# W2 chunks and token figures moved to hand-placed units, small and first loads reordered, chunk low parts all on GpSimd

### Which function is being tuned?

```python
xn = layernorm(x)                      # x: (4, 2048, 512), no scale or bias
# attention: RWKV-v4
shifted = pad(xn, ((0,0),(1,0),(0,0)))[:, :-1]
xk = mu_k*xn + (1-mu_k)*shifted        # xv, xr in the same way
r, k, v = xr @ Wr.T, xk @ Wk.T, xv @ Wv.T
att = (sigmoid(r) * wkv_v4(k, v, w, u)) @ Wo.T     # recurrence over the 2048 tokens
# feed-forward, hidden size 2048
hidden = fwht(silu(xn @ W1.T) * (xn @ W3.T))       # Walsh-Hadamard over 2048, scaled
return x + att + hidden @ W2.T
```

### What does the change do?

The rounds keep only K, V and R. The eight chunks are multiplied ahead of units 4, 8, 13, 16, 20, 24, 28 and 32 and the token figures are spread ahead of units 0, 5, 10 and 21, all on one pair of banks at a time. The high parts, folds, copies, statistics, normalising steps and sums get new places in the streams to fit. The low parts of chunks 3 to 7 move from VectorE to GpSimd, between butterfly stages of the chunk before. The vectors and the Hadamard matrix are loaded through ScalarE's queue; the first columns come in four loads, between the K weights, and chunk 0 after them. The two chunk buffers change places, so the last chunk lies in the first one.

```diff
-CHUNK_BUF = [c % 2 for c in range(W2_CHUNKS)]
+
+CHUNK_BUF = [(c + 1) % 2 for c in range(W2_CHUNKS)]
 
 
 
 K, V, R = range(3)
-ROUNDS = [("w2", 0), (0, K), ("w2", 1), (0, V), (1, K), ("w2", 2), (1, V), ("w2", 3), (2, K), ("w2", 4),
-          (2, V), ("w2", 5), (2, R), ("w2", 6), (3, K), ("w2", 7), (3, V), (3, R)]
-MIX_ROUNDS = [i for i, r in enumerate(ROUNDS) if r[0] != "w2"]
-UNITS = len(MIX_ROUNDS) * KT
+ROUNDS = [(0, K), (0, V), (1, K), (1, V), (2, K), (2, V), (2, R), (3, K), (3, V), (3, R)]
+UNITS = len(ROUNDS) * KT
 ROUND_OF = {r: i for i, r in enumerate(ROUNDS)}
-BANKS_OF = [W2_BANKS if r[0] == "w2" else KT for r in ROUNDS]
-BANKS_BEFORE = [sum(BANKS_OF[:i]) for i in range(len(ROUNDS) + 1)]
-
-COPIED_BEFORE = [sum(KT for r in ROUNDS[:i] if r[0] != "w2") for i in range(len(ROUNDS) + 1)]
 AHEAD = 4
 
 
 
+
 MIX_F = 2
-ROTATION = (4, 5, 2, 3, 6, 7)
-
-
-TOK_AT = {1: 1, 2: 8, 3: 17}
+PAIR_A, PAIR_B, PAIR_C = (4, 5), (2, 3), (6, 7)
+
+
+
+TOK_AT = (0, 5, 10, 21)
+W2_AT = (4, 8, 13, 16, 20, 24, 28, 32)
 
 
 def bank_users():
 
 
-    users, n = [ROUNDS[0], ("tok", 0)], 0
-    for r in ROUNDS[1:]:
-        users.append(r)
-        if r[0] != "w2":
-            users += [("tok", g) for g, at in TOK_AT.items() if n <= at < n + KT]
-            n += KT
-    queue, found = list(ROTATION), {}
-    for user in users:
-        k = W2_BANKS if user[0] == "w2" else 2 if user[0] == "tok" else KT
-        found[user] = queue[:k]
-        queue = queue[k:] + queue[:k]
+    found = {}
+    for n in range(UNITS):
+        rounds = PAIR_B + PAIR_C if n < 2 * KT else PAIR_C + PAIR_A
+        third = PAIR_A if n < 2 * KT else PAIR_B
+        for user, at in [(("w2", c), W2_AT[c]) for c in range(W2_CHUNKS)] + \
+                [(("tok", g), TOK_AT[g]) for g in range(GROUPS)]:
+            if at == n:
+                found[user] = third
+        if n % KT == 0:
+            found[ROUNDS[n // KT]] = rounds
...
 BANKS = bank_users()
 USERS = list(BANKS)
 
-CHUNK_AT = (-1, 0, 8, 12, 16, 20, 24, 28)
-GPSIMD_CHUNKS = 3
-
-
-FOLD_AT = tuple(MIX_ROUNDS.index(i - 1) * KT + KT - 1 for i, r in enumerate(ROUNDS) if r[0] == "w2" and i)
-PREV_AT = (19, 21, 22, 23)
+
+
+CHUNK_HI_AT = (None, 5, 10, 13, 17, 21, 25, 29)
+PREV_AT = (13, 14, 18, 19)
+SUMS_AT = (20, 24, 25, 26)
 
 
...
+            def load_first_columns(kt):
+                sp.dma_start(own_columns(0, kt), x_t[:, kt * T:kt * T + N]).then_inc(first_xt_loaded[kt], 16)
 
             def load_raw(n):
                 name, i = RAWS[n]
@@ -455,31 +448,34 @@
 
             for t in range(TT):
                 load_first_rows(t)
-            sp.dma_start(had[:, :, :], hadamard).then_inc(had_loaded, 16)
-            load_columns(0)
-            sp.dma_start(vec[:, :, :], vectors).then_inc(vec_loaded, 16)
-            sp.dma_start(on[:, :], goes_on).then_inc(vec_loaded, 16)
+            load_first_columns(0)
+            load_first_columns(1)
+            load_raw(0)
+            load_first_columns(2)
+            load_raw(1)
+            load_first_columns(3)
+            load_raw(2)
+            load_raw(3)
             load_w2(0)
-            for n in range(RAW):
-                load_raw(n)
             load_rows(1)
+            load_raw(RAW_AT[V, 0])
+            load_raw(RAW_AT[V, 1])
+            load_columns(1)
+            load_raw(RAW_AT[V, 2])
+            load_raw(RAW_AT[V, 3])
+            load_rows(2)
             load_w2(1)
-            load_columns(1)
-            for n in range(RAW, 2 * KT):
-                load_raw(n)
-            load_rows(2)
             load_columns(2)
-            for n in range(2 * KT, 3 * KT):
-                load_raw(n)
+            for kt in range(KT):
+                load_raw(RAW_AT[R, kt])
             for c in range(W2_CHUNKS):
                 if c + 2 < W2_CHUNKS:
                     load_w2(c + 2)
                 store_w2(c)
                 if c == 0:
+                    sp.dma_start(ramp[:, :], steps_left).then_inc(ramp_loaded, 16)
                     load_rows(3)
                     load_columns(3)
-                if c == 1:
-                    sp.dma_start(ramp[:, :], steps_left).then_inc(ramp_loaded, 16)
                 if c == 3:
                     load_pair(0)
...
             inverse_root(0)
-            first_chunk_lo(0)
             for kt in range(KT):
                 weight_lo((K, kt))
-            first_chunk_lo(1)
-            for kt in range(KT):
+            chunk_lo(0)
+            weight_lo((V, 0))
+            inverse_root(1)
+            for kt in range(1, KT):
                 weight_lo((V, kt))
-                if kt == 1:
-                    inverse_root(1)
-            butterflies(0)
-            inverse_root(2)
-            butterflies(1)
-            first_chunk_lo(2)
-            for kt in range(KT):
-                weight_lo((R, kt))
-            butterflies(2)
-            inverse_root(3)
-            for c in range(3, W2_CHUNKS - 1):
-                butterflies(c)
-            pair_sums(0)
-            for i in range(2):
-                weight_lo(("u", 0, i))
-            butterflies(W2_CHUNKS - 1)
+            for c in range(W2_CHUNKS):
+                butterfly(c, 1)
+                if c == 1:
+                    inverse_root(2)
+                butterfly(c, 2)
+                if c + 1 < W2_CHUNKS:
+                    chunk_lo(c + 1)
+                butterfly(c, 3)
+                if c == 2:
+                    for kt in range(KT):
+                        weight_lo((R, kt))
+                if c == 3:
+                    inverse_root(3)
+                if c == W2_CHUNKS - 2:
+                    pair_sums(0)
+                    for i in range(2):
+                        weight_lo(("u", 0, i))
             for u in (3, 1, 2):
                 for i in range(2):
...
+            def multiply_chunk(c):
+                pe.wait_ge(w2_lo, c + 1)
                 for m in range(W2_BANKS):
-                    b = BANKS[ROUNDS[i]][m]
-                    wait_bank(pe, b, ROUNDS[i])
+                    b = BANKS["w2", c][m]
+                    wait_bank(pe, b, ("w2", c))
                     tiles = slice(m * FT // W2_BANKS, (m + 1) * FT // W2_BANKS)
                     hi, lo = (w2_parts[CHUNK_BUF[c]][:, part, tiles, :].rearrange("p j c -> p (j c)")
                               for part in range(2))
                     pe.matmul(bank[b], had_r[:, :], hi, start=True, stop=False, skip_group_check=True)
                     pe.matmul(bank[b], had_r[:, :], lo, start=False, stop=True, skip_group_check=True)\
-                        .then_inc(bank_done, 1)
+                        .then_inc(w2_done, 1)
...
-            n0 = 0
             pe.wait_ge(had_loaded, 16)
-            spread_tokens(0)
-            pe.wait_ge(had_made, 1)
-            for i in range(len(ROUNDS)):
-                if i in MIX_ROUNDS:
-                    mix_round(i, n0)
-                    n0 += KT
-                else:
-                    chunk_round(i)
+            for n in range(UNITS):
+                if n in W2_AT:
+                    if n == W2_AT[0]:
+                        pe.wait_ge(had_made, 1)
+                    multiply_chunk(W2_AT.index(n))
+                if n in TOK_AT:
+                    spread_tokens(TOK_AT.index(n))
+                mix_unit(n)
...
                 if i == STRAIGHT:
 
-                    act.wait_ge(bank_done, BANKS_BEFORE[ROUND_OF[GROUPS - 1, R] + 1])
+                    wait_unit(act, UNITS - 3)
+                if i == STRAIGHT + 2:
+                    wait_unit(act, UNITS - 1)
                 if i < STRAIGHT:
...
-                        wait_w2_stored(act, W2_CHUNKS)
+                        wait_w2_stored(act, W2_CHUNKS - 1)
                     if p >= 2:
...
+            act.dma_start(vec[:, :, :], vectors).then_inc(vec_loaded, 16)
+            act.dma_start(on[:, :], goes_on).then_inc(vec_loaded, 16)
+            act.dma_start(had[:, :, :], hadamard).then_inc(had_loaded, 16)
             act.wait_ge(vec_loaded, 32)
             act.activation(exp_w[:, :], vec[:, 3, :], ACT.Exp).then_inc(exp_w_made, 1)
             act.wait_ge(had_loaded, 16)
             act.activation(had_r[:, :], had[:, 0, :], ACT.Copy).then_inc(had_made, 1)
-            chunk_hi(0)
             weight_hi((K, 0))
+            weight_hi((K, 1))
             mix_first(0)
-            weight_hi((K, 1))
-            weight_hi((K, 2))
             mix_first(1)
             mix_high(0)
+            weight_hi((K, 2))
             mix_high(1)
-            copy_odd(0)
             mix_first(2)
             weight_hi((K, 3))
             mix_high(2)
             mix_first(3)
+            chunk_hi(0)
             mix_high(3)
             mix_first(4)
             for n in range(UNITS):
@@ -893,28 +883,28 @@
                     evacuate(i)
                 if n + AHEAD < UNITS:
                     mix_high(n + AHEAD)
-                if n in FOLD_AT:
-                    copy_odd(1 + FOLD_AT.index(n))
```

(151 more changed lines are left out.)

### Where does the old version spend its time?

One profiled execution on the slowest core, in us unless ns is written; L12 is line 12 of the kernel. 1 busy time (PEld: TensorE's weight loads), 2 busy tenths in 40 slices (PEclk: granted clock), 3 DMA queues, 4 the chain that ended last, 5 costly groups with the idle time before them and its releaser, 6 DMA issues.

```text
span 465.7 us, 5327 instructions; the slowest of 8 cores (462.2 to 465.7 us)
## 1 busy us (share of the span) xinstructions
PE 405.8 (87%) x1728; PEld 328.8 (71%) x1728; DVE 380.3 (82%) x468; ACT 251.6 (54%) x412; POOL 277.4 (60%) x219
## 2 busy tenths in 40 slices
PE   2162989997979989599999998999999999987997
PEld 2132868875768867488887886887878888765885
DVE  2392596869999999559897999989899799999924
ACT  1342546755476694597469459549644827252310
POOL 1234477782627989998998998999422223141310
PEclk9655899999989999799999999999999999998999
DMA  8886249037023010532416144053859833330004
GB/s 199 259 242 163 53 101 277 30 91 180 15 77 89 19 30 0 137 90 92 145 40 178 36 146 169 14 180 90 223 194 236 296 122 112 113 127 25 0 1 180
DMA packets 40859, 55.54 MB, mean 119 GB/s; under 512 B 19072, under 2 KB 19200, under 8 KB 40832
## 3 DMA queue, kind: packets, MB, share of 16 engines
q1 hardware_dynamic: 40832, 55.20, 41.4%
HBM read 40.51 MB, written 14.68 MB: 119 GB/s over the span
## 4 chain that ended last, share of the span: by engine, by line
DVE 34%; POOL 25%; PE 15%; ACT 10%; issue 8%; DMA 5%; SPq 2%; POOLq 0%; DVEq 0%; ACTq 0%
POOL w_unit L526 7%; PE banks L615 5%; PE banks L617 4%; PE banks L616 4%; DVE hs L1188 4%; POOL w_sums L539 4%; DVE banks L1024 3%; POOL w_sums L540 3%; POOL w_sums L542 3%; DVE z L1134 3%; DVE mix L1030 3%; POOL w_sums L544 3%; DMA raw<-units 3%; DVE w_parts L993 2%; POOL w_far L526 2%
## 5 line engine op out<-in xcount | busy, mean ns | idle before, releaser
L526 POOL TENSOR_TENSOR w_down<-raw,w_down 128x512 fp32r<-128x512 f32 x20 | 31.6, 1584 | 86.0 <-ACT w_down L789 86.0
L615 PE MATMUL banks<-mix,w_kvr 128*128 128x512 f32 x160 | 66.3, 414 | 10.7 <-ACT kvr L756 5.5
L615 PE MATMUL banks<-w_down,hs 128*128 128x512 f32 x160 | 63.5, 397 | 5.6 <-DVE hs L1188 5.6
L616 PE MATMUL banks<-mix,w_kvr 128*128 128x512 f32 x160 | 65.2, 407 | 0.0
L617 PE MATMUL banks<-mix,w_kvr 128*128 128x512 f32 x160 | 64.9, 406 | 0.0
L617 PE MATMUL banks<-w_down,hs 128*128 128x512 f32 x160 | 63.3, 396 | 0.0
L616 PE MATMUL banks<-w_down,hs 128*128 128x512 f32 x160 | 62.8, 393 | 0.0
L747 ACT ACTIVATE mix<-banks 128x512 fp32r<-128x512 f32 x40 | 24.1, 602 | 52.2 <-PE banks L617 33.9
L526 POOL TENSOR_TENSOR w_unit<-w_sums,w_unit 128x512 fp32r<-128x512 f32 x32 | 46.0, 1467 | 7.3 <-ACT w_unit L789 7.3
L1030 DVE TENSOR_TENSOR mix<-banks,mix 128x512 fp32r<-128x512 f32 x40 | 27.3, 682 | 26.1 <-ACT mix L747 26.1
L615 PEld LDWEIGHTS banks<-mix,w_kvr 128*128 128x128 f32 x160 | 31.8, 199 | 20.5 <-issue 4.2
(11 more groups left out here) (124 smaller groups left out, 1031.6 us busy)
## 6 DMA issues: line engine op xcount, KB each, us to landing
raw<-units_w SPq DMA_DIRECT2D x32, 256.0 KB, 3.6
hid<-hidden_late SPq DMA_DIRECT2D x16, 512.0 KB, 5.4
w_a<-w_chunks SPq DMA_DIRECT2D x8, 512.0 KB, 3.7
w_turned<-w_c SPq DMA_DIRECT2D x8, 512.0 KB, 4.1
hidden_late<-one SPq DMA_DIRECT2D x16, 256.0 KB, 4.0
hidden_late<-hid_b SPq DMA_DIRECT2D x16, 256.0 KB, 4.3
raw<-w_turned SPq DMA_DIRECT2D x16, 256.0 KB, 3.6
raw<-units SPq DMA_DIRECT2D x12, 256.0 KB, 6.6
```

What stands on the lines that cost most here:

```text
L526: pool.tensor_tensor(to[:, 1, :], split_source(name), to[:, 0, :].bitcast(f32), ALU.subtract)\
L615: pe.matmul(to, a_hi, b_hi, start=first, stop=False, skip_group_check=True)
L616: pe.matmul(to, a_hi, b_lo, start=False, stop=False, skip_group_check=True)
```

### How long did it take before?

| what | value |
|---|---|
| time, median of 3 runs | 468.48 us (468.12 to 468.54) |
| the profiled execution | 467.47 us, span 465.7 us on the slowest core |
| TensorE busy | 405.8 us (87%) |
| VectorE busy | 380.3 us (82%) |
| GpSimd busy | 277.4 us (60%) |
| ScalarE busy | 251.6 us (54%) |
| DMA | 55.54 MB, 119 GB/s over the span |

### Did it help?

Change in run time: +3.8%.

The changed kernel took 486.15 us (median of 4 runs, 485.52 to 487.28) against 468.51 us before: a ratio of 1.0382, 95% interval 1.0357 to 1.0407. That is slower, on the other side of the forecast.

What follows compares the result with a forecast made beforehand. The prediction took the head and the rest of the mix (VectorE, TensorE and GpSimd busy) to set the time. Gains of 20 + 6 + 4 - 5 = 25 us gave 443 us, range 434 to 454 us.

Steps and rivals of the forecast that it cites:

- The head, minus 20 us by the sixth unit: Start of the kernel: unit 0 at about 17 us, the second at 21, the sixth at about 40 instead of 60.
- The wait of 10.2 us for chunk 0's low part: In the head before the change: TensorE waits 10.2 us for this part, after the first weight lands at 21.78 us.
- Six us for VectorE's lighter work: In the mix: five low parts, 8.22 us, leave VectorE; counted as 6 us saved, since it is partly idle there.
- VectorE's busy share of 106 of 120 us: Rest of the mix, 60 to 180 us: VectorE busy 106.34 of 120 us, in a stretch said to set the time.
- Four us at the turn to the up products: Swapped chunk buffers drop TensorE's 5.0 us wait for the first copy, behind the last chunk's store: 4 us saved.
- Five us for the coupling of GpSimd's later work with TensorE's end of the mix: End of the mix: GpSimd, with five more low parts, is done near 145 us; 5 us taken off the gain.
- The strongest way to the other side: In the mix: GpSimd falls behind, TensorE stops 3.5 us at each of eight chunks, 28 us; about 471 us; slower 0.05.

### Why was the prediction wrong?

The main cause, outright: TensorE takes its matmuls in order, and the eight chunk products and the token figures now stand in its stream where their inputs or their banks are not ready. In the changed kernel, in a run without a hold at 0.8125 ("at full clock" below), it stops there for 30.0 us between 30 and 200 us (10.6 + 8.4 + 6.6 + 3.0 + 1.4 us on one core). Before it stopped there for 13.2 us, 11.1 of them at token figures ahead of the second unit, which the other order of the head removes. The mix ends at 188.4 instead of 180.6 us, and the kernel takes 1.0150 times the time of before. The rest of the measured 1.0382 goes with a granted clock of 0.8125 on the profiled run's eight cores (a mean clock of 0.895 to 0.912 on four to eight cores in each of the four runs), which this kernel shows in some runs only.

The stops cost clock as well. From the start of the eighth unit (unit 7, counted from 0) to the end of the mix the kernel before takes 115.4 us and the changed one 144.0 us (medians of the cores). Of the 28.6 us between them 19 are idle time of TensorE and 9.6 are longer busy time for the same work. One core before, then the same core changed, in this stretch (length, PE busy, granted clock, DMA share, GB/s):

```profile
66.40:180.50 114.10, 103.71 (x454) 0.97 0.33 83
```

```profile
44.40:188.10 143.70, 113.91 (x458) 0.90 0.30 74
```

In it the changed kernel's TensorE was granted half clock for 27 us, in seven pieces that each follow one of the stops, where before it was 7 us. A matmul takes 0.43 us there and 0.23 us at full clock.

- **The head, minus 20 us by the sixth unit: right.** The first unit started at 18.1 us (forecast 17), the second at 23.1 (21), the sixth at 38.8 (40, against 60.9 before), all on one core. The lead was then lost: 15 us left at unit 8, 2 at unit 16. It was not lost because a lead cannot be carried: with the old loads put back the second unit started 2.8 us later and the mix ended 3.0 us later, and the kernel took 2 us more. It was lost because the stretch behind the head grew by more than the head had shrunk. Of the lead at the second unit 6 us came ahead of the first unit and 16 us between the two (20.8 us from one start to the next before, 5.1 us now), where the token figures with their 11.1 us of stops no longer stand. The wait of 10.2 us for chunk 0's low part, which the prediction put behind the landing of the first weight (21.8 us), ran beside it and ended at 22.8 us.
- **Six us for VectorE's lighter work: nothing.** With the low parts of five chunks back on VectorE the changed kernel stood at 1.0146 instead of 1.0150. In the kernel before, moving them to GpSimd alone gave 1.0028. VectorE's busy share of 106 of 120 us was not what set the pace.
- **Four us at the turn to the up products: about half.** The wait of 5.0 us for the first copy is gone; two of 2.4 us together for GpSimd's weights came in its place.
- **Five us for the coupling of GpSimd's later work with TensorE's end of the mix: the step that failed.** The stretch behind the head was to lose 5 us and lost some 29: the 21 us of lead and 8 us of lag. I had estimated it from sums of busy time. What decides is a loop, as it stands in the changed kernel at full clock before the last chunk's product (L987 and L988 are VectorE's fold, L559 and L560 butterflies, L547 the low part, L649 and L650 the product):

```profile
151.49 0.59 DVE w_b L987
152.08 0.61 DVE w_b L988
...
152.76 1.30 POOL w_a L559
154.06 2.23 POOL w_a L560
...
156.38 2.31 POOL w_b L559
158.69 1.23 POOL w_b L560
159.91 3.30 POOL w_parts L547
...
163.25 0.79 PE banks L649
164.04 0.43 PE banks L650
```

Fold of chunk 6, two butterfly stages, low part of chunk 7, product of chunk 7: 12 us, while unit 32 waits behind that product. The kernel before ran this product at 155.4 us on the same core, with the low part on VectorE and its high part one unit earlier. At other chunks the wait is for something else: chunks 2 and 5 wait 3.0 and 5.4 us for columns to be normalised out of the one bank pair, and the token figures wait for a fold out of the same pair. Chunk 1 waits 6.6 us for banks that ScalarE copies out, and the copies stand in ScalarE's stream behind a step of the mix that itself waits for columns normalised by VectorE:

```profile
52.53 0.69 ACT L726 ACTIVATE banks<-xt_prev,one_less_mu 128x512 f32<-128x512 f32 x1 [2.07 <-DVE xt_prev L1005]
53.16 2.04 ACT L742 ACTIVATE kv_prev<-banks 128x512 f32<-128x512 f32 x4
```

By the lists of banks the unit behind chunk 1 needs the third of these four copies too, so moving the chunk alone would not have freed it. From there on every round of the mix uses the same four banks; other banks for the rounds were not tried.

- **None of the three parts that were put back is to blame alone.** Low parts back on VectorE alone: 1.0146. Last token figures four units earlier alone: 1.0165 (with a new wait on GpSimd). High parts one unit earlier alone: 1.0127. The first two together: 1.0077. All three: 0.9963. The low part needs the high part and a free engine: with either one alone put back TensorE still waited 10.5 or 9.3 us for low parts, of 10.6, and with all three edits 2.3 us. Low and high parts without the token figures were not tried, so whether all three are needed stays open. The last version gains 8 us but still has no use of the head's lead. It keeps the 6.6 us at chunk 1; of the 8.4 us for normalised columns 7.2 are left, as the earlier token figures moved one such wait from chunk 5 to chunk 4; and the units wait 6.5 us for copies of banks. That these hold the rest of the lead is read from the waits; a version without them was not tried.
- **The strongest way to the other side was named and underrated.** The prediction had GpSimd fall behind, 3.5 us at each of eight chunks, 28 us in all, and 471 us, with 0.05 for slower. The chunk stops came to 25.6 us, so the size was near, but GpSimd was the last to come for only 10.6 of them; the agreement in size is in part luck. The chain of waits of the kernel before already ran through VectorE, ScalarE and GpSimd in turn, as ahead of its second unit; that was reason for a larger chance:

```profile
35.56 0.67 DVE banks L1024
36.28 0.47 issue
36.75 0.69 ACT banks L740
...
40.79 2.48 POOL w_kvr L526 x2
43.27 0.98 POOL mean_rstd L521
44.25 0.04 issue
44.29 2.08 PE banks L626 x8
```

- The Trainium skill, page "TensorE: Matmul & The Clock Gate", Part 2, says that weight loads are pulled ahead while matmuls stay in program order. For the matmuls the traces agree: unit 13, which needed no new bank, was mixed at 64.1 us, and TensorE stood 3.0 us at chunk 2 ahead of it, to 77.4 us.

### What carries over to other kernels?

An engine's early lead is worth its full size only if the stretch behind it stays as long as it was. Before counting it, look at each instruction behind it whose inputs come from a chain over other engines, and at when that chain can deliver; price the clock that such stops cost too (here 9.6 us beside 19 us of idle time). Busy shares say nothing about such a loop; its length is read step by step from the chain of waits. When two or three inputs of a stop come equally late, test the edits together as well as alone, for each alone can measure as nothing. And run a kernel again before explaining a loss whose busy time rose with the same number of instructions.

### What did the runs show that was not expected?

Cores were held at a granted clock of 0.8125 for a fixed stretch. In the profiled run of the first measurement it lasted 161.6 to 162.4 us on every one of the eight cores, began at 140 to 142 us on six of them and at 172 us on two, each time 4.0 to 5.7 us after a return from half to full clock, and ended in the midst of dense work. Two cores in the up products, where the work is the same; first core 0 of that run, then core 5 of the changed kernel's later run without it (stretch, length, PE busy, clock, DMA share, GB/s):

```profile
200.00:240.00 40.00, 40.00 (x154) 0.81 0.33 98
240.00:280.00 40.00, 40.00 (x154) 0.81 0.29 89
```

```profile
200.00:240.00 40.00, 39.01 (x172) 1.00 0.33 105
240.00:280.00 40.00, 38.39 (x170) 1.00 0.33 107
```

154 matmuls in 40 us against 170 to 172. In one of the first four runs the four cores with a mean clock of 0.895 to 0.902 ended at 483.2 to 485.5 us and the four others (0.953 to 0.960) at 470.3 to 475.0 us. In the 74 later runs, of all kernels together, 17 had cores with such a low mean clock: 9 of 28 of the kernel before, 1 of 5 of the changed one. In 15 of them it was one pair of neighbouring cores (0 and 1, 2 and 3, and so on), in two a group of four (0 to 3, 4 to 7). One of these two, of the version with all three edits, took 495.33 us with four cores at a mean clock of 0.803 to 0.816, which fits a hold over nearly all of the span. Why all four runs of the first measurement had it stays open: chance, the chip, or the changed kernel on that chip.

The Trainium skill, page "TensorE: Matmul & The Clock Gate", Part 1, tells of a limiter at 13/16 of the clock that takes a whole die when three of its cores run dense matmuls, and holds while the load lasts. The level agrees. The rest does not agree with these runs: in the changed kernel's later profiled run all eight cores ran the up products densely from 240 to 400 us at a granted clock of 1.00, in most of the runs with such a low mean clock one pair of cores had it and its neighbours did not, and in the profiled run it ended after 162 us under the same load; the measurement decides.
